# Row sums between two value tiles: a reordering on three engines of an attention and feed-forward kernel

### What does this kernel compute?

```python
xn = layernorm(layernorm(x)) * norm_g + norm_b     # queries
q = (xn @ Wq).reshape(b, n, h, dh)                 # keys and values: layernorm(x) @ Wkv
k = concatenate([null_k, k]); v = concatenate([null_v, v])
q = l2norm(q) * q_scale
k = l2norm(k) * k_scale
sim = einsum('bhid,bhjd->bhij', q, k) * 8.0 - slopes * distance, causal
attn = softmax(sim)
out = einsum('bhij,bhjd->bhid', attn, v).reshape(b, n, h * dh) @ Wout
x = x + layernorm(out)
x = x + layernorm(quantised(layernorm(x)) @ quantised(weight).T + bias)
```

### What does the change do?

In the steps 0, 1, 2, 3 and 7, where there is a pair before whose sums are due, TensorE fills the first work tile (`MIDDLE`) ahead of the sums instead of behind them. ScalarE takes the roots ahead of the high part of k, and the logarithm and exponential of the sums behind the evacuation of that first tile. VectorE normalises ahead of the split of k. The other steps are as they were.

```diff
--- before.py
+++ after.py
@@ -173,6 +173,10 @@
     def behind(self, v):
 
         return v >= 0 or not self.first
+
+    def sums_late(self, u):
+
+        return u in (0, 1, 2, 3, 7) and self.behind(u - 1)
 
     def pair(self, v):
 
@@ -743,18 +747,22 @@
                     if c.ahead(group_of(u)[1]):
                         squares(c, u)
                     exps(c, u, 0)
-                    if c.ahead(u + 2):
+                    if c.ahead(u + 2) and not c.sums_late(u):
                         high_k(c, u + 2)
                     if c.ahead(group_of(u)[1]):
                         roots(c, u)
+                    if c.ahead(u + 2) and c.sums_late(u):
+                        high_k(c, u + 2)
                     if u in (2, 3, 7) and not c.first:
                         rstd_of(fvar_ready, (c.b - 1) * 3 + (2, 3, 7).index(u), fmv, flnv, fvar_ln, frstd, frstd_ready)
                     exps(c, u, 1)
                     if c.last and u == PAIRS - 1:
                         exps(c, u, 2)
-                    if c.behind(u - 1):
+                    if c.behind(u - 1) and not c.sums_late(u):
                         root_sum(c, u - 1)
                     evacuate_work(c, c.place(MIDDLE, u))
+                    if c.sums_late(u):
+                        root_sum(c, u - 1)
                     evacuate_work(c, c.place(LATE, u))
                     evacuate_work(c, c.closing(u))
                     if u in (0, 1) and not c.last:
@@ -1032,13 +1040,15 @@
                         scores(c, u, 2)
                     if u == 6:
                         fill(c, c.place(MIDDLE, u))
-                    if c.behind(u - 1):
+                    if c.behind(u - 1) and not c.sums_late(u):
                         sums(c, u - 1)
                     if c.first and u == 0:
                         pe.wait_ge(w_v_low, 1)
                         pe.wait_ge(late_in, 16 * N_LATE)
                     if u != 6:
                         fill(c, c.place(MIDDLE, u))
+                    if c.sums_late(u):
+                        sums(c, u - 1)
                     if c.ahead(group_of(u)[1]):
                         pe.wait_ge(work_evacuated[0], c.tok(u) + 1)
                     fill(c, c.place(LATE, u))
@@ -1465,10 +1475,12 @@
                         dequantise(width, wd_ready if c.first else xd_ready)
                     if c.ahead(group_of(u)[1]):
                         reduce_squares(c, u)
-                    if c.ahead(u + 2):
+                    if c.ahead(u + 2) and not c.sums_late(u):
                         split_k(c, u + 2)
                     if c.ahead(group_of(u)[1]):
                         normalise(c, u)
+                    if c.ahead(u + 2) and c.sums_late(u):
+                        split_k(c, u + 2)
                     if not c.last:
                         if u == 0:
                             prep_stats(c.b + 1)
```

### Where does the old version spend its time?

The page is one execution under the profiler, slowest core; times in us unless marked ns, Lnnn a source line. Parts: engine busy times, 40 slices in busy tenths (PEclk is TensorE's granted clock), DMA queues, the critical chain, the costliest instruction groups (busy, mean ns, idle before and its releaser), DMA issues.

```text
span 755.5 us, 19944 instructions
## 1 busy us (share of the span) xinstructions
PE 717.2 (95%) x6538; PEld 531.9 (70%) x6538; DVE 529.4 (70%) x1012; ACT 470.6 (62%) x811; POOL 446.3 (59%) x1175
## 2 busy tenths in 40 slices
PE   4699999999999999999999999999999999999993
PEld 3467767876787777877678767877778776787673
DVE  6664756788758875688667886588856886558537
ACT  4566766476646767477674767467674776647531
POOL 4255666367646675457663675466754676636850
PEclk9899999999999999999999999999999999999997
DMA  6500000000100001000010001000010000100010
GB/s 149 111 3 3 15 3 2 1 3 2 43 1 0 1 0 43 0 0 0 1 42 0 1 0 43 1 0 1 0 43 0 0 1 0 30 2 2 1 29 15
DMA packets 16239, 11.19 MB, mean 15 GB/s; under 512 B 1563, under 2 KB 15403, under 8 KB 16093
## 3 DMA queue, kind: packets, MB, share of 16 engines
q1 hardware_dynamic: 15534, 8.80, 4.6%
q0 software_dynamic: 640, 1.69, 1.1%
HBM read 8.32 MB, written 2.16 MB: 14 GB/s over the span
## 4 chain that ended last, share of the span: by engine, by line
PE 74%; DVE 16%; issue 3%; ACT 3%; POOL 2%; DMA 0%; DVEq 0%; SPq 0%; POOLq 0%; ACTq 0%
PE ps_scores L883 20%; PE ps_heads L902 13%; PE ps_work L931 9%; PE ps_work L946 8%; PE ps_work L829 7%; PE ps_work L830 5%; PE ps_work L831 5%; PE ps_work L914 4%; DVE qn L1259 2%; PE ps_work L912 2%; DVE kn L1259 1%; ACT k_hi L664 1%; DVE ss L1242 1%; DVE g_s L1326 1%; DVE g_s L1324 1%
## 5 line engine op out<-in xcount | busy, mean ns | idle before, releaser
L528 POOL TENSOR_SCALAR_AFFINE_SELECT probs<-probs 128x128 f32<-128x128 f32 (+1 forms) x512 | 124.5, 279 | 244.3 <-ACT probs L626 239.6
L626 ACT ACTIVATE probs<-ps_scores 128x1024 f32<-128x1024 f32 (+2 forms) x192 | 170.1, 886 | 77.3 <-PE ps_scores L883 76.7
L552 POOL TENSOR_TENSOR added<-added,probs 128x258 f32<-128x258 f32 (+2 forms) x384 | 166.5, 440 | 20.1
L902 PE MATMUL ps_heads<-probs,v_sb 128*64 128x512 f32 (+4 forms) x1280 | 156.8, 388 | 1.4 <-POOL probs L528 1.4
L902 PEld LDWEIGHTS ps_heads<-probs,v_sb 128*64 128x64 f32 x1280 | 82.1, 136 | 82.1 <-issue 70.3
L542 POOL TENSOR_TENSOR added<-probs 128x386 f32<-128x386 f32 x128 | 115.1, 920 | 0.0
L883 PE MATMUL ps_scores<-q_hi,k_hi 64*128 64x512 f32 (+4 forms) x640 | 104.0, 321 | 0.7 <-DVE kn L1259 0.7
L649 ACT ACTIVATE r_s<-ps_work 128x512 f32<-128x512 f32 x64 | 38.3, 599 | 106.0 <-PE ps_work L914 105.9
L1242 DVE TENSOR_REDUCE ss<-sq 128x16 f32<-128x1024 f32 x64 | 77.9, 1218 | 26.5 <-ACT sq L638 26.5
L883 PE MATMUL ps_scores<-q_lo,k_hi 64*128 64x512 f32 (+4 forms) x640 | 93.5, 289 | 0.0
L883 PE MATMUL ps_scores<-q_hi,k_lo 64*128 64x512 f32 (+4 forms) x640 | 92.9, 287 | 0.0
(11 more groups left out here) (178 smaller groups left out, 1401.6 us busy)
## 6 DMA issues: line engine op xcount, KB each, us to landing
x_in<-in_L_attn_x_dram SPq DMA_DIRECT2D x8, 256.0 KB, 3.0
x<-in_L_attn_x_dram SPq DMA_DIRECT2D x8, 256.0 KB, 2.9
out_dram<-g_s SPq DMA_DIRECT2D x7, 256.0 KB, 2.4
heads<-in_L_attn_Wkv_dram SPq DMA_DIRECT2D x2, 512.0 KB, 5.8
k_rows<-in_krows_dram POOLq DMA_DIRECT2D x2, 493.9 KB, 12.6
heads<-in_L_attn_Wq_dram SPq DMA_DIRECT2D x1, 512.0 KB, 5.9
wout_sb<-in_L_attn_Wout_dram SPq DMA_DIRECT2D x1, 512.0 KB, 15.3
k_rows<-in_krows_dram POOLq DMA_DIRECT2D x2, 164.6 KB, 6.4
```

The lines of the kernel that those rows point to most:

```text
L528: last = pool.affine_select(out=tk, in_=tk, compare_op=ALU.is_ge, fill=0.0, base=0, pattern=[[1, width]], channel_multiplier=-1)
L552: pool.tensor_tensor(a[:, at:], a[:, at:], p[:, PCOL[kt]:PCOL[kt] + QN[kt]], ALU.add) \
L626: act.activation(probs_sb[v % 2][:, :, p0:p0 + CW[j]], ps_scores[:, k % 4:k % 4 + 2, 0:CW[j]], ACT.Exp) \
L902: mm = pe.matmul(ps_heads[HALF[half], Q0[kt]:], v_sb[:, kt, h0:h0 + DH], probs[u % 2][half][:, PCOL[kt]:PCOL[kt] + QN[kt]], start=(kt == 0 ...
```

### How fast was the old version?

| | before |
|---|---|
| median of 3 runs | 760.99 us (757.37 to 761.09) |
| profiled execution | 757.29 us, its span 755.5 us |
| TensorE matmul busy | 717.2 us (95%) |
| TensorE weight load busy | 531.9 us (70%) |
| VectorE busy | 529.4 us (70%) |
| ScalarE busy | 470.6 us (62%) |
| GpSimd busy | 446.3 us (59%) |
| mean granted TensorE clock | 0.989 of full |
| chain that ended last | PE 74%, DVE 16%, issue 3%, ACT 3%, POOL 2% |

### What happened to the run time?

Slower: a run takes 1.4% more time than it did.

| | before | after |
|---|---|---|
| median, the six runs of each beside one another | 760.2 us (757.2 to 761.09) | 769.57 us (767.03 to 772.19) |
| ratio | | 1.0143 [1.0117, 1.0169] |
| profiled execution | 757.29 us, span 755.5 us | 768.71 us, span 767.0 us |
| TensorE matmul busy | 717.2 us | 728.6 us |
| mean granted clock | 0.989 | 0.989 |

The change makes the kernel slower by 1.43%. The span grew by 11.5 us and TensorE's busy time by 11.4 us, at the same granted clock and with the same 6,538 matmul instructions. Nearly all of the added time is listed as time in a matmul, and next to none as idle.

A forecast was written before the change was run, and what follows sets the result against it. TensorE was taken to bound the changed stretch. Added turns summed to 8.7 us in value-tile steps and 1.4 us in output-product steps, 10 us at most, cut to 7 us: 768 us, range 760 to 773.

The forecast's parts named there:

- the forecast loss: Whole kernel: added turns in value-tile and output-product steps cost 7 us, taken below an upper estimate of 10 us.
- the release of the first tile's bank: Ahead of the value tile: normalising's release of bank 0 is no wait now; the 0.20 us there is a turn.
- The rival forecast of 755 us: Value-tile steps: 0.20 us is a late bank release that the sums fill, 30 steps gain it; chance of faster 0.10.
- the later split of k and the later roots: Changed steps: both keep enough slack, since TensorE needs their bank only some 1.5 us on.
- The turn from the heads to a value tile: Value-tile steps: an added turn, at most as dear as sums to value tile, 0.20 us; tiny last matmuls may cheapen it.
- the upper estimate of 10 us: Whole kernel: 0.29 us in each of 30 value-tile steps, 8.7 us, plus 1.4 us in 8 output-product steps.
- the cut to 7 us: Whole kernel: 7 us taken instead of 10, since the heads' tiny last matmuls may make their turn cheaper.
- The steps with the output product: Eight output-product steps: added turns cost twice 0.09 us in each, 1.4 us in all.
- The normalising moved forward: VectorE in the changed steps: normalising and its release of bank 0 come about 0.9 us earlier.

### Why was the prediction right?

The prediction was 768 us in a range of 760 to 773, slower; the measured time was 769.57 us, 1.43% [1.17%, 1.69%] slower. The direction and the mechanism were right. That 768 came so near is in part luck: the forecast loss was 7 us, and the span grew by 11.5 us. The medians lie 9.4 us apart, and the forecast had been counted from 761 us, where the runs of the kernel before beside the changed one had a median of 760.2 us.

**The main cause.** TensorE bounds the kernel in the changed steps, and the change makes it go in and out of its column halves twice a step instead of once. The heads (the probabilities times the values) and the row sums are fp32 matmuls in pairs of 64 weight columns, side by side on the two halves of the array's columns; the value tiles and the output product have weights of 128 columns. With the sums between two tiles, the order halves, full, halves, full replaces halves, halves, full. In the trace the first matmul of the tile behind the heads takes 0.43 us instead of 0.23, and the short sums behind the tile 0.37 instead of 0.27. That makes a step with value tiles 0.30 us longer (29 of 30 such steps) and one with the output product 0.29 us (7 steps). With a last step of 0.21 us and the thirtieth, which became 0.13 us shorter, that is 11.0 of the 11.5 us by which the span grew.

**That it is the turn.** With nothing moved, and two extra fp32 matmuls on the column halves put between the value tiles, the stretch from the heads to the last scores took 5.67 us; with one full-width fp32 matmul of the same 0.43 us of work in that place it took 5.31 us, against 4.88 us with neither. The difference of 0.36 us is the turn into the halves and out of them, with every wait of the kernel before left as it was. The value tiles are fp32r, a second type for fp32 data; the full-width fp32 matmul between them cost its work alone, so the change of number type is not the cause. The weight loads show the same: behind the full-width matmul the next tile's weights loaded while it was still at work, and behind the two halves the loader stood idle for 0.39 us first. The Trainium skill, in TensorEngine Tiling (Array Packing), section Tiling Modes, says that a change of the tiling mode, as against a change of tile, drains TensorE. By that sentence the added turns cost time, and these two runs agree with it, at 0.36 us for a pair of turns.

**That the release of the first tile's bank is no wait before the change.** The prediction said that the 0.20 us which the first tile lost before the change were a turn and not a late release by the normalising. Right: the normalising had ended 0.67 us ahead of the tile's first weight load. After the change the second tile stands behind the sums, its weight load comes 2.4 us after the normalising has ended, and it has the same 0.60 us of idle loader and the same 0.43 us. The rival forecast of 755 us, by which the sums would fill a late release, had nothing to gain.

**That the later split of k and the later roots keep enough slack.** Right for the whole change, though the slack was smaller than was said: the split of k ended 0.79 us ahead of the sums, not some 1.5. How little that is shows in the parts. ScalarE's and VectorE's part alone cost 1.61% [1.08%, 2.15%], since sums in their old place wait for the late split of k; TensorE's part alone cost 3.08% [2.57%, 3.58%], since besides its turns a tile that follows the heads at once waits for the late normalising. The two parts take each other's wait away, and what is left is the turns.

**The terms of the sum.** The turn from the heads to a value tile had been put at 0.20 us "at most", with the thought that the tiny last matmuls of the heads make it cheaper. It measured 0.20 us, so the upper estimate of 10 us was the better one and the cut to 7 us was the mis-sized term. The steps with the output product had been put at twice 0.09 us each. Seven of them cost 0.29 us, since a turn out of the halves costs the product 0.20 us too: its two parts take 2 x 3.77 us, where the whole had taken 7.34. The normalising moved forward by 0.78 us, measured from the end of the sum of squares, not 0.9.

### What carries over to other kernels?

When TensorE is the bound, count in its program how often it goes from pairs of matmuls on its column halves to full-width ones and back, and keep the work on the halves together: here a pair of turns cost 0.30 us in the change and 0.36 us where it was put in by itself. The idle weight loader in the profile (0.60 us ahead of a tile's first load) names as its releaser whatever came last; compare the end of that releaser with the start of the load, and look at the same line in a step where no releaser is named, before a reordering is built on it. Where a change moves several engines, run its parts alone, but read them as parts: two halves that each cost 1.6% and 3.1% made 1.4% together.

### What did the runs show of the hardware that was not expected?

**64 weight columns are not yet column halves.** A single fp32r matmul of 64 weight columns on the lower half, between full-width tiles, made no turn (0.12 us, then 0.23), while a pair of fp32 matmuls side by side on both halves cost 0.36 us beyond its work. Whether the use of the upper half or the number type on the halves makes the difference stays open; no run had one fp32 matmul on the lower half alone. The turn out of the halves cost the same 0.20 us ahead of an fp32r value tile (0.43 instead of 0.23) and ahead of the fp32 output product (2 x 3.77 instead of 7.34).

**A longer loop on TensorE stalled at its seam.** The kernel with 62 more fp32 matmuls on the column halves (two instructions each, 6,662 in the trace instead of 6,538) stood still for 2.77 us at the start of a turn of the loop, with no releaser, and the clock fell behind it. Timeline and then windows (us, busy of PE, PEld, DVE, ACT and POOL, clock, DMA share, GB/s) of that kernel:

```profile
212.56 1.11 PE L931 MATMUL ps_work<-ident,qn 128*128 128x128 f32 x4 [2.77 <-issue]
```

```profile
205.00:209.00 4.00, 4.00 (x34) 2.21 (x32) 2.30 (x7) 1.69 (x4) 2.20 (x4) 1.00 0.02 6
209.00:213.00 4.00, 1.23 (x24) 1.13 (x21) 1.24 (x2) 1.08 (x2) 2.01 (x8) 0.85 0.44 127
213.00:217.00 4.00, 4.00 (x20) 3.68 (x20) 0.75 (x1) 1.42 (x2) 1.80 (x5) 0.50 0.29 80
```

TensorE stood idle from 209.79 to 212.56, and the granted clock was at 0.50 of full, its level of 1.2 GHz, for the 4 us behind that. The instruction queue q8 took more packets than before. The kernel before, the one with 31 more full-width fp32 matmuls, and this one:

```profile
q8 instruction: 21, 0.34, 0.2%
q8 instruction: 30, 0.49, 0.3%
q8 instruction: 66, 1.08, 0.5%
```

Between 190 and 640 us, in the loop, that queue took no packet in the kernel before, 9 in the second and 43 in the third. The kernel before had no such stall there, the second one (4.77 us, at 206.87) and the third five: one stall for each 9 packets above the 21. The five, with the slow stretch behind each, made 23.6 us. The Trainium skill, in Runtime: NRT & Kernel Launch, section Instruction fetch mechanics, says that a taken branch to a target outside the window of instructions that are held stalls the engine on a fetch. The added packets and the stalls at the seam of the loop agree with it; what size the loop may have was not measured. Four more matmul instructions, each with its weight load, in each of four steps were enough for a stall at every seam, and two more in each for a single one. So an experiment that adds matmuls to a long loop is read by its stretches in the trace and not by its time alone.
